# Second bias of the routed tiles added by VectorE instead of two matmuls, and an altered order of routing, turns and end

## The chip, the cores and the metric

The kernel runs on one core of one Trainium2 chip. The metric is the device time of one execution in microseconds. The core has a TensorE (matmuls and transposes), a VectorE (DVE), a ScalarE (ACT), a GpSimd (POOL) and a SyncE (SP), each with an instruction queue of its own, and 16 DMA engines. They wait for each other by semaphores.

## The reference

32 sequences of 256 tokens with 128 features go through a layer norm; the sum of the input, an attention with 16 heads and a mixture of experts is the output. `xn` is the normalised input.

```
x  = source                                    # (32, 256, 128)
xn = layernorm(x)
# attention: 16 heads of 64; note that the softmax runs over the queries (axis 2)
q, k, v = xn @ Wq + bq, xn @ Wk + bk, xn @ Wv + bv
attn = softmax(q k^T / 8 + causal mask, axis=queries)
y1 = concat(attn @ v) @ Wc + bc
# experts: 8 routed, the best 2 of each token, and 1 shared
scores = softmax(xn @ gate_w.T);  idx = top2(scores + gate_b);  cw = scores at idx
h1, h3 = xn @ w1[e].T + b1[e], xn @ w3[e].T + b3[e]
g, l = split of h1 * h3 (even, odd);  a = min(g, 7) * sigmoid(1.702 g) * (clip(l, -7, 7) + 1)
y2 = sum over the 2 experts of cw * (a @ w2[e].T + b2[e])  +  the same with the shared weights, unweighted
out = x + y1 + y2
```

## The kernel before

**Turns.** All engines run the same loop, `dstep(k)` for k = 0 to 127 and a few more to drain. Turn k handles 4 of the 16 heads of sequence b = k // 4; d = k % 4. TensorE's turn is: scores of k, values of k-2, projections of q and k for k+1 (banks `p_qk` and `p_v`), output projection of k-2 (added up in `p_acc`), projection of v for k, and pieces of other work between. All banks of PSUM are in use, so each piece waits until another engine has emptied its bank.

**Experts.** A `Duo` is a pair of 128-token tiles that goes through a swiglu unit in one turn. Duos with d = 0 are the 256 tokens of a sequence for the shared expert, in every fourth turn. From sequence 7 to 30 the turns with d = 1, 2, 3 take duos of routed tiles: 72 of them, `u.r` their number. A unit takes several turns. GpSimd gathers the tile's tokens two turns ahead (`gather`), TensorE turns them (`turn_xu`), multiplies in two halves in bank `p_h` (`unit_in`, the second half overwrites the first, so it waits for `hgl_done`), VectorE and ACT make the activation (`unit_product`, clips, tanh, `unit_gate`, `unit_linear`), TensorE multiplies by w2 in turn k+2 (`unit_out`). Of a routed duo that goes to `p_qk`, the bias `b2` of the expert is added by one more matmul per tile (a matrix `ones2` with two rows of ones against `b2r`, high and low part), ACT scales it by the token's weight into `yu` in turn k+3 (`weigh`), and GpSimd adds the tile's rows to `sum_dram` by an indirect DMA (`add_tile`). Weights of an expert are found by a register that TensorE loads from `tile_expert` (`load_experts`, line 928).

**Sums.** `sum_dram` starts as a copy of the input. Tiles and sequences are added one after another: every addition waits until the one before has landed (`before_add`). A sequence (`yout`, written by `finish` from `p_acc` in VectorE's turn 4b+5) is added in GpSimd's turn 4b+6. At the end SP copies `sum_dram` to the output in three pieces, the last two when the additions are done.

**Routing.** The 64 tiles of tokens are normalised and turned in 16 groups of 4 (`group_turns`: the turn at whose end TensorE turns the group, `turn_xn`); ACT and VectorE split it in a high and a low part (`split_xnT`), TensorE makes the gate's logits in the turn after (`gate`), VectorE sums them (`sum_logits`). All of this uses `p_h`, like the units. After 8 groups the first half of the tokens is routed, after 16 the second: softmax, choice of two experts (`choose`), a count of the tokens of each expert by two matmuls (`count_tokens`), places (`place`, `place_choice`), in the turns of `max_at` to `place_second_at`. VectorE waits after each of these 52 operations for its end (`then`). GpSimd scatters token numbers and weights to `slots_dram` by 64 indirect DMAs for each half, a few in each turn (`scatters_at`).
`w13_turns` and `w2_turns` are turns in which an expert's weights are turned in `p_o`.

VectorE's turn is: masks with maxima in four parts (the first two of 128x256, the last two of 128x128 operations), between them the first product of the unit, then the second product, `split_xu`, clips, `sum_logits`, weights' split, statistics (turns 0 to 4), routing, `invert_denom`, `scale_values`, `finish`, and the two last operations of the unit.

## Time and profile before

| | us |
|---|---|
| three timed runs | 1158.5, 1153.83, 1164.24 |
| their median | 1158.5 |
| the profiled execution | 1151.21 |
| its span in the trace | 1149.2 |
| TensorE busy | 1089.8 (95%) |
| VectorE, ACT, GpSimd busy | 740.3, 865.0, 587.4 |
| mean granted clock of TensorE | 0.983 of full |

The span is the time from the first to the last instruction of the trace. Busy time of TensorE counts matmuls with modelled ends that overlap; a gap between them is idle time. Register, branch and semaphore instructions are not counted as busy. A granted clock of 1 is 2.4 GHz, of 0.5 is 1.2 GHz.

### The profile page before, as it was taken

The page shows a single profiled execution, that of the slowest core. Times are in us where ns is not written, and L with a number is a line of the kernel's source. Part 1 is how long each engine was busy: PE and PEld are TensorE (multiplying, and loading weights), DVE is VectorE, ACT ScalarE, POOL GpSimd, SP SyncE. Part 2 cuts the span into 40 slices and gives each one's busy share as a digit, 9 for nine tenths or more (in the row PEclk, how much of TensorE's full clock was granted, in tenths as well). Part 3 has the DMA queues.
Part 4 walks back from the last instruction along what each step waited for, and adds up shares of the span by engine and source line. Part 5 has one row for each costly group of instructions (what it writes and reads, how often), then busy time and mean ns, then how long its engine had stood idle before and what let it go on. Part 6 is the DMA issues. An engine that isn't in the chain of part 4 may idle for free.

```text
span 1149.2 us, 29218 instructions
## 1 busy us (share of the span) xinstructions
PE 1089.8 (95%) x9216; PEld 955.3 (83%) x9216; DVE 740.3 (64%) x3358; ACT 865.0 (75%) x3118; POOL 587.4 (51%) x562
## 2 busy tenths in 40 slices
PE   3899989988899999999999999999999999999995
PEld 1778877877788888888888888888888888888884
DVE  6666776676766666666666566666666666666662
ACT  2677757676687887887877787878878878878784
POOL 2322127775356766677665555454454554454532
PEclk9899989998899999999999999999999999999998
DMA  9565414211122222122222222422222222222213
GB/s 240 166 218 161 116 23 117 85 34 27 18 31 38 40 35 36 25 41 38 37 36 41 31 39 41 108 41 39 35 27 39 40 38 37 38 29 34 40 18 90
DMA packets 91297, 68.01 MB, mean 59 GB/s; under 512 B 17822, under 2 KB 84819, under 8 KB 91004
## 3 DMA queue, kind: packets, MB, share of 16 engines
q0 software_dynamic: 38208, 23.38, 16.5%
q1 hardware_dynamic: 44620, 38.57, 11.3%
q10 hardware_dynamic: 8320, 4.19, 1.5%
q8 instruction: 79, 1.29, 0.5%
q14 instruction: 70, 0.57, 0.2%
HBM read 39.45 MB, written 35.01 MB: 65 GB/s over the span
## 4 chain that ended last, share of the span: by engine, by line
PE 58%; DMA 13%; POOL 9%; issue 9%; DVE 5%; ACT 4%; SPq 1%; POOLq 0%; DVEq 0%; ACTq 0%
DMA sum_dram<-yu,slots 12%; PE p_o L904 10%; PE p_sa L849 6%; PE p_acc L918 6%; PE p_h L750 4%; PE p_v L750 3%; PE p_v L752 3%; PE p_v L751 3%; PE p_sk L854 3%; POOL xu L545 3%; POOL slots_dram L534 3%; ACT probs L656 3%; PE p_h L752 3%; PE p_h L751 3%; POOL sum_dram L558 2%
## 5 line engine op out<-in xcount | busy, mean ns | idle before, releaser
L656 ACT ACTIVATE probs<-masked_s,neg_max 128x256 f32<-128x256 f32 (+1 forms) x1024 | 450.7, 447 | 0.2 <-DVE neg_max L1219 0.2
L558 POOL DMA_INDIRECT sum_dram<-yu,slots x144 | 229.8, 1596 | 260.8 <-DMA sum_dram<-yu,slots 129.1
L1248 DVE TENSOR_TENSOR hgl<-p_h,h 128x256 f32<-128x256 f32 x208 | 88.2, 424 | 222.5 <-ACT h L676 220.8
L676 ACT ACTIVATE h<-p_h 128x256 f32<-128x256 f32 x208 | 77.8, 374 | 165.7 <-PE p_h L752 165.7
L656 ACT ACTIVATION_READ_ACCUMULATOR probs<-masked_s,neg_max 128x1 f32 x1024 | 197.8, 193 | 0.0
L904 PE MATMUL p_o<-probs,vs 128*64 128x256 f32 (+1 forms) x2048 | 196.7, 335 | 0.6 <-DVE w L1081 0.6
L904 PEld LDWEIGHTS p_o<-probs,vs 128*64 128x64 f32 x2048 | 128.0, 138 | 55.2 <-issue 2.8
L854 PE MATMUL p_sk<-qk 64*128 64x128 f32 x1024 | 171.6, 289 | 0.0
L545 POOL DMA_INDIRECT xu<-xn_dram,slots x144 | 144.6, 1004 | 49.3 <-issue 42.9
L854 PEld LDWEIGHTS p_sk<-qk 64*128 64x128 f32 x1024 | 145.2, 190 | 5.5
L534 POOL DMA_INDIRECT slots_dram<-pairs,slot_row x128 | 127.3, 994 | 41.4 <-issue 37.2
L849 PE MATMUL p_sa<-qk 64*128 64x256 f32 x512 | 147.8, 410 | 0.6 <-issue 0.6
L918 PEld LDWEIGHTS p_acc<-wc,headsT 128*128 128x128 f32 x1024 | 133.3, 192 | 12.0 <-ACT headsT L667 3.1
L918 PE MATMUL p_acc<-wc,headsT 128*128 128x128 f32 x1024 | 136.8, 277 | 2.3 <-ACT headsT L667 2.3
L849 PE MATMUL p_sb<-qk 64*128 64x256 f32 x512 | 134.1, 383 | 0.0
L1219 DVE CUSTOM_DVE_ANT_0 masked_s<-p_sk,mask 128x128 f32<-128x128 f32 x512 | 117.6, 285 | 0.0
L667 ACT ACTIVATE headsT<-p_o 128x512 f32<-128x512 f32 x128 | 76.1, 594 | 47.4 <-PE p_o L904 47.4
L564 POOL DMA_DIRECT2D sum_dram<-yout x32 | 41.0, 1282 | 129.8 <-DVE yout L1275 68.6
L1219 DVE CUSTOM_DVE_ANT_0 masked_s<-p_sa,mask 128x256 f32<-128x256 f32 x256 | 97.4, 418 | 4.0 <-PE p_sa L849 3.9
L849 PEld LDWEIGHTS p_sa<-qk 64*128 64x128 f32 x512 | 87.6, 190 | 13.7 <-issue 4.3
L1219 DVE CUSTOM_DVE_ANT_0 masked_s<-p_sb,mask 128x256 f32<-128x256 f32 x256 | 97.2, 417 | 0.2
L1228 DVE RECIPROCAL rdenom<-denom 128x8 f32<-128x8 f32 x128 | 25.9, 203 | 106.0 <-ACT probs L656 105.7
(197 smaller groups left out, 2790.2 us busy)
## 6 DMA issues: line engine op xcount, KB each, us to landing
xnT_dram<-xnT SPq DMA_DIRECT2D x32, 256.0 KB, 2.6
xT<-xnT_dram SPq DMA_DIRECT2D x30, 256.0 KB, 2.6
xg<-in_L_attn_source SPq DMA_DIRECT2D x16, 256.0 KB, 3.3
xs<-in_L_attn_source ACTq DMA_DIRECT2D x8, 512.0 KB, 6.3
xn_dram<-xg SPq DMA_DIRECT2D x16, 256.0 KB, 3.5
sum_dram<-yout POOLq DMA_DIRECT2D x32, 128.0 KB
xu<-xn_dram,slots POOLq DMA_INDIRECT x144
sum_dram<-yu,slots POOLq DMA_INDIRECT x144
```

Source lines behind the costliest of these rows:

```text
L534: pool.indirect_dma_start(out=slots_dram[h][:, :], out_offset=bass.IndirectOffsetOnAxis(ap=slot_row[:, h, c, t:t + 1], axis=0), in_=pairs[ ...
L545: pool.indirect_dma_start(out=xu[:, u.r % 2, i, :], out_offset=None, in_=xn_dram[:, :], in_offset=bass.IndirectOffsetOnAxis(ap=slots[:, t, ...
L558: pool.indirect_dma_start(out=sum_dram[:, :], out_offset=bass.IndirectOffsetOnAxis(ap=slots[:, 2 * u.r + i, 0:1].bitcast(U32), axis=0), in ...
L656: ins = act.activation(probs[:, k % 2, x, hh, cols], masked_s[:, x, hh, cols], ACT.Exp, bias=neg_max[:, x, hh, kt:kt + 1], scale=-1.0, acc ...
L676: act.activation(h3[:, i, :], p_h[:, 2 * P:4 * P], ACT.Copy).then_inc(h3_ready, 1)
L750: pe.matmul(dst, stat[0], mov[0], start=start, stop=False, **kw)
L849: return pe.matmul(p_s[hh][:, x * L:(x + 1) * L], qk[rows, x, 1, 0:P], qk[rows, x, 0, :], start=True, stop=True, skip_group_check=True)
L854: return pe.matmul(p_sk[:, (2 * hh + x) * P:(2 * hh + x + 1) * P], qk[rows, x, 1, P:L], qk[rows, x, 0, P:L], start=True, stop=True, skip_g ...
L904: ins = pe.matmul(p_o[rows, x * L + kt * P:(x + 1) * L], vs[:, k % 2, kt, x * P + DK * hh:x * P + DK * (hh + 1)], probs[:, k % 2, x, hh, Q ...
L918: ins = pe.matmul(p_acc[:, tt * P:(tt + 1) * P], headsT[:, k % 2, x * L + tt * P:x * L + (tt + 1) * P], wc[:, 2 * d + x, :], start=(d == 0 ...
L1219: ins = dve.tensor_tensor_reduce(out=masked_s[:, x, hh, cols], in0=scores, in1=mask[:, 0:QCOLS[kt]], scale=-SCALE, scalar=-MASKED, op0=ALU ...
L1248: dve.tensor_tensor(hgl[:, i, :], p_h[:, 0:2 * P], h3[:, i, :], ALU.mult).then_inc(hgl_done, 1)
```

## The change

- **Second bias.** `ones2`, `b2r`, the split of the bias and the two bias matmuls of a routed duo are gone. `b2` of all experts is loaded once, the same in all partitions (`b2_all`, in SP's turn 20). ACT weighs the tile as before; then VectorE, in turn k+3 ahead of `invert_denom`, loads the number of the expert into a register for each tile and adds weight x bias to `yu` (`add_bias`). `yu` has three buffers instead of two. GpSimd adds the tile a turn later, in k+4.
- **Sequences.** Sequence b is added in GpSimd's turn 4(b+2), where no tiles are added; sequence 30 in turn 126; sequence 31 not at all.
- **End.** SP loads the rows of the last sequence from `sum_dram` when all additions are done, VectorE adds the bias (`base_of_last`) and `finish(31)` adds that to `p_acc`; SP stores the result to the output.
- **Turns.** Groups are turned in other turns, such that none is turned in one with d = 0 (but the first); a gate in a turn with d = 0 stands at that turn's end and is summed by VectorE a turn later. A unit's first half in such a turn waits for the split of the group. VectorE splits a group after its first mask part instead of after its second. Weights w13 are turned in turns 4, 8, 12, 16, 20, 22, 23, 24.
- **Routing.** The second half is one turn earlier. The count stands after the values of turns 13 and 25 instead of at the end of turns 12 and 25. Of the choice, only what the count needs stays ahead of `invert_denom` and `scale_values`; weighing, token places and tile numbers come after.
- GpSimd scatters (3, 1, 2, 1) slots of the second half by k % 4 instead of (1, 1, 2, 3).

```diff
+def seq_added_at(k, end):
+
+    if k == DS * (end - 1) + 2:
+        return end - 2
+    return k // DS - 2 if k % DS == 0 and 0 <= k // DS - 2 < end - 2 else None
...
-    RT_CHOSEN, RT_COUNTED, RT_FIRST, RT_STEPS = 25, 37, 43, 52
-    adds_of_tile, adds_of_seq = order_of_adds(B)
+    RT_CHOSEN, RT_COUNTED, RT_FIRST, RT_STEPS = 21, 37, 43, 52
...
-        group_turns = (0, 1, 2, 4, 5, 6, 8, 9, 10, 14, 16, 17, 18, 20, 21)
-        w13_turns = (3, 6, 7, 10, 15, 19, 22, 23)
+        last_in = sem("last_in")
+        last_based = sem("last_based")
+
+        group_turns = (0, 1, 2, 3, 5, 6, 7, 9, 10, 11, 14, 15, 17, 18, 19)
+        w13_turns = (4, 8, 12, 16, 20, 22, 23, 24)
         w2_turns = (26, 27)
-        max_at, softmax_at, first_at, second_at = (9, 22), (10, 23), (11, 24), (12, 25)
-        count_at, place_at, place_first_at, place_second_at = (12, 25), (13, 26), (14, 27), (15, 28)
+        max_at, softmax_at, first_at, second_at = (9, 21), (10, 22), (11, 23), (12, 24)
+        count_at, place_at, place_first_at, place_second_at = (13, 25), (13, 25), (14, 26), (15, 27)
+        def summed_at(k):
+            late = group_at(k - 2) if k % DS == 1 else None
+            now = group_at(k - 1) if k % DS else None
+            return [g for g in (late, now) if g is not None]
...
-            return (1, 1, 2, 3)[k % DS] if k >= DS * FIRST_R + 1 else 0
+            return (3, 1, 2, 1)[k % DS] if k >= DS * FIRST_R + 1 else 0
...
+                if k == DS * FIRST_R - 8:
+                    sp.dma_start(b2_all[:, :], b2.rearrange("e (a d) -> a (e d)", a=1).to_broadcast([P, E * P])).then_inc(bias_in, 16)
...
-            sp.wait_ge(added, 16 * (adds_of_seq[END_R - 1] + 1))
+            sp.wait_ge(added, 16 * adds)
+            sp.dma_start(last_sum[:, :, :], sum_dram[END_R * L:TOKENS].rearrange("(t p) d -> p t d", p=P)).then_inc(last_in, 16)
             copy_out(TOKENS // HALVES, END_R * L)
-            sp.wait_ge(added, 16 * (adds_of_seq[B - 1] + 1))
-            copy_out(END_R * L, TOKENS)
+            sp.wait_ge(y_ready, B)
+            sp.dma_start(out_rows[END_R * L:TOKENS].rearrange("(t p) d -> p t d", p=P), yout[(B - 1) % 2][:, :, :]).then_inc(out_stored, 16)
...
-                    if duo(k - 3).routed:
-                        add_tile(duo(k - 3), i)
+                    if duo(k - 4).routed:
+                        add_tile(duo(k - 4), i)
-                if k % DS == 2 and k > DS:
-                    add_seq(k // DS - 1)
+                if seq_added_at(k, B) is not None:
+                    add_seq(seq_added_at(k, B))
...
-                    if u.r >= 2:
-                        act.wait_ge(added, 16 * (adds_of_tile[u.r - 2, i] + 1))
-                    act.activation(yu[:, u.r % 2, i, :], p_qk[:, i * P:(i + 1) * P], ACT.Copy, scale=weight_of_tile(2 * u.r + i)).then_inc(yu_ready, 1)
+                    if u.r >= 3:
+                        act.wait_ge(added, 16 * (adds_of_tile[u.r - 3, i] + 1))
+                    act.activation(yu[:, u.r % 3, i, :], p_qk[:, i * P:(i + 1) * P], ACT.Copy, scale=weight_of_tile(2 * u.r + i)).then_inc(y_weighed, 1)
...
+            def gate(g, k):
                 pe.wait_ge(xnT_lo, g + 1)
+                pe.wait_ge(hgl_done, units_to(k))
...
+                        pe.wait_ge(y_weighed, 2 * u.r + 2)
...
+                    if group_at(k - 1) is not None:
+                        pe.wait_ge(xnT_lo, group_at(k - 1) + 1)
...
-                    pe.matmul(p_qk[:, i * P:(i + 1) * P], aT[:, u.n % 2, i, :], w2T[:, where[i]], start=(i == 0), stop=False, skip_group_check=True)
-                for i in range(2):
-                    ins = pe.matmul(p_qk[:, i * P:(i + 1) * P], ones2[:, :], b2r[:, where[i]], start=False, stop=True, skip_group_check=True)
+                    ins = pe.matmul(p_qk[:, i * P:(i + 1) * P], aT[:, u.n % 2, i, :], w2T[:, where[i]], start=True, stop=True, skip_group_check=True)
...
                 values(k - 2)
+                for h in range(HALVES):
+                    if k == count_at[h]:
+                        count_tokens(h, k)
...
-                if group_at(k - 1) is not None:
-                    gate(group_at(k - 1))
+                if group_at(k - 1) is not None and k % DS:
+                    gate(group_at(k - 1), k)
...
+                if group_at(k - 1) is not None and k % DS == 0:
+                    gate(group_at(k - 1), k)
...
+            def weigh_choice(h, c):
...
+            def add_bias(u):
+                if u.r == 0:
+                    dve.wait_ge(bias_in, 16)
+                for i in range(2):
+                    t = 2 * u.r + i
+                    e = dve.value_load(tile_expert[0:1, t:t + 1], min_val=0, max_val=E - 1)
+                    dve.wait_ge(y_weighed, t + 1)
+                    dve.scalar_tensor_tensor(out=yu[:, u.r % 3, i, :], in0=b2_all[:, bass.ds(e * P, P)], scalar=weight_of_tile(t),
+                                             in1=yu[:, u.r % 3, i, :], op0=ALU.mult, op1=ALU.add).then_inc(yu_ready, 1)
+
             def finish(b):
...
-                dve.tensor_tensor(yout[b % 2][:, :, :], p_acc[:, 0:L].rearrange("p (t d) -> p t d", t=KT),
-                                  out_bias[:, 2, :].unsqueeze(1).to_broadcast([P, KT, P]), ALU.add).then_inc(y_ready, 1)
+                base = out_bias[:, 2, :].unsqueeze(1).to_broadcast([P, KT, P])
+                if b == B - 1:
+                    dve.wait_ge(last_based, 1)
+                    base = last_sum[:, :, :]
+                dve.tensor_tensor(yout[b % 2][:, :, :], p_acc[:, 0:L].rearrange("p (t d) -> p t d", t=KT), base, ALU.add).then_inc(y_ready, 1)
...
+            def base_of_last():
+                dve.wait_ge(last_in, 16)
+                dve.tensor_tensor(last_sum[:, :, :], last_sum[:, :, :], out_bias[:, 2, :].unsqueeze(1).to_broadcast([P, KT, P]),
+                                  ALU.add).then_inc(last_based, 1)
 
             def dstep(k):
                 u = duo(k)
                 mask_and_max(k, 0)
+                if group_at(k - 1) is not None:
+                    split_xnT(group_at(k - 1))
                 if u.there:
                     unit_product(u, 0)
                 mask_and_max(k, 1)
-                if group_at(k - 1) is not None:
-                    split_xnT(group_at(k - 1))
                 mask_and_max(k, 2)
                 mask_and_max(k, 3)
                 if u.there:
@@ -1292,8 +1310,8 @@
                 if u.there:
                     unit_clip(u)
                     unit_clip_linear(u)
-                if group_at(k - 1) is not None:
-                    sum_logits(group_at(k - 1))
+                for g in summed_at(k):
+                    sum_logits(g)
                 if at(w13_turns, k) is not None:
                     split_w13(at(w13_turns, k), p_o)
                 g = stats_at(k)
@@ -1310,18 +1328,32 @@
                     if k == softmax_at[h]:
                         gate_softmax(h)
                     if k == first_at[h]:
-                        choose_first(h)
+                        choose(h, 0)
                     if k == second_at[h]:
-                        choose_second(h)
+                        choose(h, 1)
+                        sum_choices(h)
                     if k == place_at[h]:
-                        place(h)
+                        place_tiles(h)
+                    if k == place_second_at[h]:
+                        place_choice(h, 1)
+                if duo(k - 3).routed:
+                    add_bias(duo(k - 3))
+                invert_denom(k)
+                scale_values(k)
+                for h in range(HALVES):
+                    if k == first_at[h]:
+                        weigh_choice(h, 0)
+                    if k == second_at[h]:
+                        weigh_choice(h, 1)
+                    if k == place_at[h]:
+                        place_tokens(h)
                     if k == place_first_at[h]:
-                        place_first(h)
+                        place_choice(h, 0)
                         assert steps_done[0] == RT_STEPS * h + RT_FIRST, steps_done[0]
                     if k == place_second_at[h]:
-                        place_second(h)
-                invert_denom(k)
-                scale_values(k)
+                        number_tiles(h)
+                if k == LAST + 1:
+                    base_of_last()
                 if k > DS and k % DS == 1:
                     finish(k // DS - 1)
                 if u.there:
```

## Rows read from the trace of the kernel before

**Rows 1.** The page: busy time, share of the span and instructions of each engine.

```profile
PE 1089.8 (95%) x9216; PEld 955.3 (83%) x9216; DVE 740.3 (64%) x3358; ACT 865.0 (75%) x3118; POOL 587.4 (51%) x562
```

**Rows 2.** Stages by window: length, busy us (count) of PE, PEld, DVE, ACT, POOL; clock; DMA share; GB/s.

```profile
127.30:184.10 56.80, 48.56 (x399) 41.18 (x398) 42.67 (x176) 35.07 (x127) 15.98 (x22) 0.94 0.21 55
...
233.20:300.40 67.20, 56.34 (x451) 48.63 (x450) 47.79 (x201) 42.54 (x153) 38.33 (x39) 0.90 0.09 19
300.40:625.90 325.50, 324.89 (x2773) 287.37 (x2772) 212.14 (x951) 260.73 (x954) 213.96 (x178) 1.00 0.24 34
625.90:1105.10 479.20, 478.48 (x4089) 423.32 (x4088) 311.20 (x1401) 386.65 (x1415) 236.90 (x183) 1.00 0.26 41
```

**Rows 3.** Waits of PE from 32 to 330 us: total, times, longest.

```profile
PE p_h L815 <- DVE chosen L1153: 10.0, 2, 5.7
PE p_h L796 <- DVE hgl L1248: 6.9, 4, 3.2
PE p_v L750 <- DVE vs L1237: 6.3, 3, 2.9
```

**Rows 4.** Timeline of PE, 600 to 618 us: start, us, line, tiles.

```profile
608.33 0.61 PE L973 MATMUL p_qk<-w2T,aT 128*128 x4
...
609.04 0.48 PE L849 MATMUL p_sa<-qk 64*128 64x256 f32 x1
...
616.97 0.61 PE L965 MATMUL p_acc<-w2T,aT 128*128 128x128 f32 x4
617.51 0.48 PE L849 MATMUL p_sa<-qk 64*128 64x256 f32 x1
```

**Rows 5.** Instructions of line 928 (register loads): ns min/median/max, first and last start.

```profile
L928 PEldq TENSOR_LOAD <-tile_expert x144: 294/298/489, 284.6 to 1095.2; - x144
L928 PEldq FUSED_REGOPS  x144: 151/151/165, 285.1 to 1095.6; - x144
```

**Rows 6.** Timeline of DVE, 763 to 800 us; idle time before in brackets.

```profile
776.58 0.42 DVE L1248 TENSOR_TENSOR hgl<-p_h,h 128x256 f32<-128x256 f32 x1 [0.21 <-ACT h L676]
...
781.60 0.28 DVE L1255 TENSOR_SCALAR lclip<-hgl 128x256 f32<-128x256 f32 x1
782.59 0.20 DVE L1228 RECIPROCAL rdenom<-denom 128x8 f32<-128x8 f32 x1 [0.70 <-ACT probs L656]
...
785.24 0.42 DVE L1248 TENSOR_TENSOR hgl<-p_h,h 128x256 f32<-128x256 f32 x1
```

**Rows 7.** Timeline of PEld (weight loads), 763 to 800 us.

```profile
777.26 0.19 PEld L750 LDWEIGHTS p_h<-w,xuT 128*128 128x128 f32 x1
...
785.90 0.19 PEld L750 LDWEIGHTS p_h<-w,xuT 128*128 128x128 f32 x1
```

**Rows 8.** Timeline of DVE, 143 to 154 us: masks, then count.

```profile
150.87 0.42 DVE L1219 CUSTOM_DVE_ANT_0 masked_s<-p_sa,mask 128x256 f32<-128x256 f32 x1 [1.31 <-PE p_sa L849]
...
153.27 0.42 DVE L1160 COPY count<-p_h 128x256 f32<-128x256 f32 x1
```

**Rows 9.** Timeline of POOL, 520 to 600 us: two additions of sequences.

```profile
557.38 1.30 POOL L564 DMA_DIRECT2D sum_dram<-yout  x1 [1.03 <-DMA sum_dram<-yu,slots]
...
592.66 1.30 POOL L564 DMA_DIRECT2D sum_dram<-yout  x1 [1.25 <-DMA sum_dram<-yu,slots]
```

**Rows 10.** Timeline of POOL, 1105 to 1150 us: last additions.

```profile
1107.62 1.67 POOL L558 DMA_INDIRECT sum_dram<-yu,slots  x1 [7.68 <-ACT yu L695]
...
1132.52 1.27 POOL L564 DMA_DIRECT2D sum_dram<-yout  x1 [2.85 <-issue]
```

**Rows 11.** Timeline of DVE, 1112 to 1124 us.

```profile
1115.23 0.20 DVE L1228 RECIPROCAL rdenom<-denom 128x8 f32<-128x8 f32 x1 [0.85 <-ACT probs L656]
```

**Rows 12.** DMA issues: out of sum_dram, KB, us to landing.

```profile
out<-sum_dram SPq DMA_DIRECT2D x1, 1920.0 KB, 7.6
...
out<-sum_dram SPq DMA_DIRECT2D x1, 128.0 KB, 2.3
```

**Rows 13.** Timeline of SP, 1120 to 1150 us: the last two copies.

```profile
1136.04 9.51 SPq L413 DMA_DIRECT2D out<-sum_dram  x2
```

More of the change, by code:

```diff
@@ L50, in order_of_adds @@
     for k in range(DS * end + 3):
-        if Duo(k - 3, end).routed:
+        if Duo(k - 4, end).routed:
             for i in range(2):
-                of_tile[Duo(k - 3, end).r, i] = n
+                of_tile[Duo(k - 4, end).r, i] = n
                 n += 1
-        if k % DS == 2 and k > DS:
-            of_seq[k // DS - 1] = n
+        b = seq_added_at(k, end)
+        if b is not None:
+            of_seq[b] = n
             n += 1
-    return of_tile, of_seq
+    return of_tile, of_seq, n
 def build(nc, source, Wq, bq, Wk, bk, Wv, bv, Wc, bc, gate_w, gate_b, w1, b1, w3, b3, w2, b2,
@@ L121, in build @@
         qkv_bias = [sb(f"qkv_bias{k}", [3, H * DK], F32R if k else F32) for k in range(3)]
-        b2r = sb("b2r", [P, NE * P], F32R)
+        b2_all = sb("b2_all", [P, E * P])
         gate_bb = sb("gate_bb", [P, E])
@@ L127, in build @@
         bias13_raw = sb("bias13_raw", [2 * NE, 2 * P])
-        bias2 = [sb(f"bias2_{k}", [NE, P], F32R if k else F32) for k in range(3)]
         xs = sb("xs", [P, XS, 2 * GROUP, P])
@@ L384, in _ @@
                 sp.dma_start(wqkv[part][ROW:P, :, :].bitcast(F32), qkv_bias[1 + part][:, :].bitcast(F32)).then_inc(qkv_bias_in, 16)
-            sp.wait_ge(zeroed, 1)
-            sp.wait_ge(bias_hi, 1)
-            sp.wait_ge(bias_lo, 1)
-            for part, row in enumerate((0, 32)):
-                sp.dma_start(b2r[row:row + 1, :].bitcast(F32).rearrange("p (e d) -> p e d", e=NE), bias2[1 + part][:, :].bitcast(F32)).then_inc(bias_in, 16)
             sp.wait_ge(zeroed_dve, 1)
@@ L476, in _ @@
         def _(pool):
-            pool.memset(b2r[:, :].bitcast(F32), 0.0).then_inc(zeroed, 1)
             pool.memset(ident[:, :], 0.0).then_inc(zeroed, 1)
@@ L558, in add_tile @@
                 pool.indirect_dma_start(out=sum_dram[:, :], out_offset=bass.IndirectOffsetOnAxis(ap=slots[:, 2 * u.r + i, 0:1].bitcast(U32), axis=0),
-                                        in_=yu[:, u.r % 2, i, :], in_offset=None, compute_op=ALU.add).then_inc(added, 16)
+                                        in_=yu[:, u.r % 3, i, :], in_offset=None, compute_op=ALU.add).then_inc(added, 16)
             def add_seq(b):
@@ L797, in turn_xn @@
                 ins.then_inc(xnT_done, 1)
-            def gate(g):
+            def gate(g, k):
                 pe.wait_ge(xnT_lo, g + 1)
+                pe.wait_ge(hgl_done, units_to(k))
                 for t in range(GROUP):
@@ L1007, in dstep @@
                     unit_out(duo(k - 2), k)
+                if group_at(k - 1) is not None and k % DS == 0:
+                    gate(group_at(k - 1), k)
                 if group_at(k) is not None:
                     turn_xn(group_at(k), k)
-                for h in range(HALVES):
-                    if k == count_at[h]:
-                        count_tokens(h, k)
             turn_xn(0, 0)
@@ L1019, in _ @@
             pe.wait_ge(weights_ready, 3)
-            gate(0)
-            pe.wait_ge(bias_in, 16 * 2)
+            gate(0, -1)
             pe.wait_ge(small_in, 16 * SMALL)
@@ L1029, in _ @@
             dve.memset(zeros[:, :], 0.0).then_inc(zeroed_dve, 1)
-            dve.memset(ones2[:, :].bitcast(F32), 0.0).then_inc(zeroed_dve, 1)
-            dve.wait_ge(zeroed_dve, 2)
-            for row in (0, 32):
-                dve.memset(ones2[row:row + 1, :].bitcast(F32), 1.0)
             dve.memset(ones[:, :].bitcast(F32), 1.0)
```

35 lines of the change are left out of this document (11 added, 24 removed).

## The prediction

> **What bounds the kernel now.** I read the page first: TensorE is busy for 1089.8 of 1149.2 us [rows 1]. Then I cut the span into stages. From 300.4 to 1105.1 us, where routed tiles run, TensorE is busy for 803.4 of 804.7 us [rows 2], at full clock. The matmul times show the same thing with more detail: four turns take about 34.2 us and repeat to within hundredths. So in this stage only matmul time, or a new wait longer than the slack of its chain, moves the end. Ahead of it, from 127.3 to 184.1 and from 233.2 to 300.4 us, TensorE idles for 8.2 and 10.9 us at a granted clock of 0.94 and 0.90 [rows 2]. What ends the idle time there is VectorE: the two counts wait 10.0 us for `chosen`, the turning of normalised groups 6.9 us for `hgl`, V projections 6.3 us for `vs` [rows 3]. The tail is a third stage with its own chain (below). The profiled execution took 1151.2 us, 2.0 more than its span; the median of the three timed runs is 1158.5, 7.3 above it. I make the sum on the span and put the difference on the median.
>
> **1. The bias matmuls go (72 turns).** A turn that ends in a routed output has the last of four w2 passes, then two bias matmuls; the next turn's scores begin 0.71 us after the first w2 matmul (608.33 to 609.04). A turn that ends in a shared output has the same four passes without bias: 0.54 us (616.97 to 617.51) [rows 4]. So two bias matmuls cost 0.17 us. 72 x 0.17 = 12.2 us, or 0.5 us in each of 24 sequences. That is the ceiling of this part.
>
> **2. VectorE gets two additions and two register loads.** `add_bias` stands between the clips and `invert_denom` in turns with k%4 = 0, 1, 2. An addition of 128 columns takes about 0.2 us at its pitch (half of a 128x256 operation's 0.42 us). The loads are new on VectorE. On TensorE's sequencer one is a load of 0.30 us and a register operation of 0.15 us [rows 5]; with the gaps between them I put it at 0.65 us, an estimate, and add 0.1 us for the address of the slice: 0.75 us a tile. No row shows one on VectorE, so bounds: at best the loads hide entirely behind queued operations (TensorE's 144 do: they leave no gap that costs in [rows 4]) and only 0.4 us of data work stays, less than the idle 0.70 us ahead of `rdenom`, so delay 0; at worst each takes 1.0 us. In a typical turn `lclip` starts at 781.60 and `rdenom` at 782.59, after 0.70 us of idle time that ACT's exponentials end [rows 6]. If the first load starts with `lclip`, `rdenom` comes two loads and one addition later: middle 1.7 us, so 0.7 late; worst 2.2 us, so 1.2 late. I take 0.7: TensorE's own load is the nearest row.
>
> Who waits for that? `rdenom`, `vs`, `tg`, `act_a` and the next turn's first masks move by the delay. `vs` has 1.8 us of room and `act_a` 3 us by the same timelines. The tight one is `hgl` of the next turn's first unit half: in a turn with k%4 = 2 it starts at 785.24 and ends at 785.66 [rows 6], and the weights of the second half, which overwrite its bank, load at 785.90 [rows 7]. With 0.08 us for the signal that is 0.16 us of room, with no idle time ahead of `hgl`, since `finish` stands there. In a turn with k%4 = 1 it is 0.18 and 0.21 us of idle time [rows 6, 7]; in k%4 = 3 0.18 and about 0.1. Since the turns k%4 = 0 and 1 also get 0.17 us shorter on TensorE, the rooms become 0.22, 0 and 0.3 us. A stall in one turn gives the next chain the same time back, so the stalls are 0.7-0.22 = 0.48; 0.7-0-0.48 = 0.22; 0.7-0.3-0.22 = 0.18, of which the last is half covered by masks that start earlier: 0.1. Together 0.8 against 0.5 gained: +0.3, or +7 us over 24 sequences. At delay 0.5 it would be 0.28+0.22+0 = 0.5: nothing won, nothing lost; that is where the sign turns.
>
> Of the load's length: what a row shows is TensorE's, above. The Trainium skill, Advanced Engine Details and Errata, Clock Domains, gives VectorE's sequencer 0.96 GHz against 1.2 for TensorE's; by it 0.65 us would be some 0.81, the delay 1.0, and the sum some 18 us more than with 0.7. No row of this trace shows it.
>
> **3. Routing and turns.** I followed TensorE and VectorE through the routing turns by adding the durations of their operations in the new order; [rows 8] has the piece that decides. Before, the count at the end of turn 12 waits 5.7 us for `chosen` [rows 3]. Afterwards weighing and copies (1.3 us) come after it, so `chosen` is there 1.3 us sooner, and the count stands in turn 13 behind scores and values, some 3 us later. But group 10 is now turned in turn 11, its gate stands at the end of turn 12, and `sum_logits` for it in VectorE's turn 13 behind all eight masks. The count waits for `gates_before(13)`, so for that sum. From `chosen`: `rdenom` and `vs` 0.9, weighing 1.3, `tg` and `act_a` 0.9, masks 2.4 (150.87 to 153.27 [rows 8]), sum 0.2: 5.7 us. The wait stays 5 to 6 us; it has a new cause. To this come waits of the shared unit for `xnT_lo` in turns 4, 8, 12, 16, 20, where the first mask of VectorE starts 2.8 to 4 us into TensorE's turn and mask and split take 1.3, against 3.0 us at which the unit wants it: 1 to 2 us each, less 1.4 us of a gate wait in turn 5 and 0.7 in turn 1 that go. I come to +4 us up to 184 us with one drop of the clock counted (3.4 us), as now, and another near turn 16 (1.7). From 184 to 233 two gates, a turn of a group and one w13 turn have left for earlier: -2.8, +1.2 for turn 20.
> The second half is better placed: the first choice in turn 23, which has no unit, instead of 24; number_tiles in 27 instead of 28. The waits in turn 25, 2.9 us for `vs` and 4.3 (10.0 less 5.7) for `chosen` [rows 3], shrink to about 0.9 and 1.3, and that of turn 29 for `vs` (2 us) vanishes, and with them their half-clock stretches: turns 23 to 29 took 67.2 us [rows 2] and come to 57.4 by the same adding up. -9.8, of which I give back 2 for masks of turns 26 and 27 that come late and the clock. Sum of the front: +4 +1 (turns 4 and 8) -1.6 -7.8 = -4.4, say -4. Fewer DMAs and memsets ahead of the weights: -0.3.
> GpSimd: its sequence additions are 35.3 us apart (557.38 to 592.66 [rows 9]) while h1's slots are scattered, against 34.2 of TensorE; it falls behind until turns 64 and 68 wait for `xu`, about 2 us together. With sequences in the turns without tiles I add up 34.8: -1.5. The move of tile additions one turn back is covered by the third `yu` buffer.
>
> **4. The end.** Seven additions run one after another at 4.1 us, from 1107.62 on; the last is issued at 1132.52 [rows 10] and has landed at 1136.04. The first starts when ACT has weighed tile pair 121. Now it needs `add_bias` in VectorE's turn 124, which stands ahead of the `rdenom` at 1115.23 [rows 11]; so the chain starts at 1115.5, 7.9 us later, and lands at 1143.9. Last sequence is no longer added but its sum is loaded: that saves an addition (4.5 us) behind `yout`. But the large copy of 1920 KB waits for all additions too: 1143.9 + 0.5 (behind the small load) + 7.6 [rows 12] = 1152.0, where now the copy starts at 1136.04 [rows 13], and the last store, whose 0.5 us of issue ends at 1145.55, lands at 1145.05 + 2.3 = 1147.4. The small path (2.5 load, 0.9 adding, 2.3 store) ends before it, at 1150. So +4.6 us: the shorter end is hidden by the copy. Bounds: -3.3 if the chain did not shift (the copy would land at 1144.1); +6.
>
> **Sum.** -0.3 -4 +7 -1.5 +4.6 = +5.8 us: span 1155, profiled execution 1157, median 1164.3. A measurement of this kernel can tell 1%, 11.6 us; by that it is no change.
>
> **Rivals.**
> A, the loads hide completely: VectorE's sequencer takes the loads while earlier operations run, as TensorE's does [rows 5], and 0.70 us of idle time [rows 6] takes the additions. Against it: `split_xu`, queued just ahead, waits for ACT, so little can be done early. Then part 2 costs nothing and 12 us come through: -0.3 -4 -12 -1.5 +4.6 = -13.2, 1145.
> B, slower: in VectorE's turns k%4 = 0, 1, 2 the two loads stand behind `lclip` at 0.9 us each, between my middle and my worst. It decides from a delay of 0.5 us. At 2 x 0.9 + 0.2 - 0.99 = 1.0: 0.78 + 0.22 + 0.48 = 1.48, less 0.5: 0.98 a sequence, +24; with the rest -0.3 -4 -1.5 +4.6 it is +23, 1181. At the worst load, delay 1.2, it is 9 us more, 1190. For it: rooms of 0 to 0.3 us; against: stalls may overlap more than I let them. The clock ratio of the Trainium skill's page named above, Advanced Engine Details and Errata, would lead to this rival.
> C, the change does not do what it says for routing: the wait at the count grows and VectorE, 42.7 us busy of the 56.8 from 127.3 us on [rows 2], stays late through turns 14 to 16; the front is +8 instead of -4: 1176.
>
> **How the numbers follow.** Forecast 0.45, A 0.20, B 0.25, C 0.10. The forecast's own range is 1152 to 1175 (delay 0.4 to 0.85, front +-5). The range reaches to A and past B: 1145 to 1184. Faster by over 1% (below 1147): A, 0.2. Within: most of the forecast, 0.45. Slower: B, C, 0.35.
>
> **What would show it.** In the profile after: no matmul at p_qk<-b2r; turns of 8.43 to 8.8 us, with an idle or late weight load for the second unit half in k%4 = 1 and 2; a loaded register on VectorE's queue and the start of the two additions against `lclip`; `rdenom` with no idle time ahead of it; a count in turn 13 that waits for `logits`; no wait for `vs` in turns 25 and 29; the seven last additions starting near 1115, and the out copy after them as the last thing. Wrong I would be if the routed stage shrinks by over 8 us (loads hidden) or if the tail is shorter.

## The result, and the profile after

The changed kernel takes 1150.2 us (median of ten runs, 1147.8 to 1153.3) against 1159.3 for the kernel before in the same session: ratio 0.993, 95% interval 0.991 to 0.996. That is a gain of 0.7%, small but clear of the noise, and inside the 1% that I called no change; the time forecast was 1164.3, a small loss. The range held the time, the sign was wrong. The profiled execution took 1150.6 us with a span of 1148.6; of before it took 1151.2 with a span of 1149.2. So the two profiled executions differ by 0.6 us and the medians by 9. Both facts need an explanation.

I cut both spans at the same turns (a turn starts with its first score matmul, `p_sa`, on TensorE's timeline). Lengths in us; "end" runs from turn 124 to the end of the span:

| kernel | to turn 0 | 0-11 | 12-16 | 17-22 | 23-29 | 30-71 | 72-123 | end | span |
|---|---|---|---|---|---|---|---|---|---|
| before | 32.0 | 102.5 | 49.5 | 49.1 | 67.3 | 360.7 | 444.0 | 44.1 | 1149.2 |
| after | 33.0 | 104.3 | 56.2 | 47.1 | 60.5 | 357.0 | 441.9 | 48.6 | 1148.6 |
| difference | +1.0 | +1.8 | +6.7 | -2.0 | -6.8 | -3.7 | -2.1 | +4.5 | -0.6 |

The stages by window, turns 11 to 16, 23 to 29, 30 to 71 and 72 to 123 (columns as in [rows 2], which has the first two for before):

```profile
129.80:193.50 63.70, 52.41 (x421) 46.18 (x420) 43.21 (x176) 36.51 (x128) 17.97 (x27) 0.89 0.31 84
240.60:301.10 60.50, 53.83 (x455) 46.46 (x454) 47.41 (x198) 42.91 (x153) 37.20 (x39) 0.97 0.12 25
301.10:658.10 357.00, 356.07 (x3003) 311.24 (x3002) 250.30 (x1111) 289.25 (x1059) 231.28 (x192) 1.00 0.25 35
658.10:1100.00 441.90, 440.72 (x3720) 385.39 (x3718) 308.21 (x1378) 359.25 (x1317) 220.95 (x168) 1.00 0.27 41
```

The first routing stretch is worse: 63.7 us at a granted clock of 0.89 where it was 56.8 at 0.94. The second is better: 60.5 at 0.97 for 67.2 at 0.90. In the routed stage (the last two rows) TensorE now idles for 2.1 us in 799. TensorE's waits from 32 to 330 us, to hold against [rows 3]:

```profile
PE p_h L824 <- DVE logits L1205: 5.8, 1, 5.8
PE p_h L758 <- DVE xnT L1105: 4.4, 4, 2.1
...
PE p_v L758 <- DVE vs L1237: 0.4, 1, 0.4
```

The count no longer waits for `chosen` twice (10.0 us) but once for `logits` (5.8 us); the shared unit has new waits for `xnT`; the wait of the values for `vs` fell from 6.3 to 0.4 us.

A turn that ends in a routed output, on TensorE's timeline (before: [rows 4]):

```profile
606.68 0.61 PE L984 MATMUL p_qk<-w2T,aT 128*128 x4
607.22 0.48 PE L858 MATMUL p_sa<-qk 64*128 64x256 f32 x1
```

The scores start 0.54 us after the first w2 matmul; it was 0.71. The bias matmuls were worth 0.17 us a turn, as worked out. What VectorE has in their place: the instructions of the register load on its own sequencer (min/median/max ns, first and last start), of all 144 loads and then of the two loads of one turn, and VectorE's timeline through that turn, the third of a sequence (k%4 = 2; VectorE before: [rows 6]):

```profile
L1276 DVEq TENSOR_LOAD <-tile_expert x144: 297/301/559, 327.2 to 1120.2; - x144
L1276 DVEq FUSED_REGOPS  x144: 190/190/216, 327.8 to 1120.6; - x144
...
L1276 DVEq TENSOR_LOAD <-tile_expert x1: 310/310/310, 752.0 to 752.0; - x1
...
L1276 DVEq TENSOR_LOAD <-tile_expert x1: 300/300/300, 752.8 to 752.8; - x1
```

```profile
751.46 0.42 DVE L1248 TENSOR_TENSOR hgl<-p_h,h 128x256 f32<-128x256 f32 x1 [1.54 <-ACT h L684]
752.00 0.42 DVE L1243 TENSOR_TENSOR xuT<-p_o,xuT 128x256 fp32r<-128x256 f32 x1
752.34 0.28 DVE L1252 TENSOR_SCALAR gmin<-hgl 128x256 f32<-128x256 f32 x1
752.54 0.29 DVE L1255 TENSOR_SCALAR lclip<-hgl 128x256 f32<-128x256 f32 x1
752.77 0.35 DVE L1278 SCALAR_TENSOR_TENSOR yu<-b_all,slots,yu 128x128 f32<-128x128 f32 x1
753.54 0.35 DVE L1278 SCALAR_TENSOR_TENSOR yu<-b_all,slots,yu 128x128 f32<-128x128 f32 x1 [0.42 <-issue]
753.81 0.20 DVE L1228 RECIPROCAL rdenom<-denom 128x8 f32<-128x8 f32 x1
```

The first addition starts 0.23 us after `lclip`, back to back. Its load has already run: it starts at 752.0 us together with `split_xu` (the line that writes `xuT`), and ends before the clips do. In 69 of the 72 turns it starts 0.02 us behind the start of `split_xu`, some 0.5 us ahead of `lclip` (the last three turns have no `split_xu`); it never starts in a wait of VectorE, not even in the 1.5 to 2.0 us for which `hgl` waits just ahead. Only the second load shows. It starts at 752.8, with the first addition, and the second addition follows that one by 0.77 us, with 0.42 us of idle time that the view puts down to "issue". From `lclip` to `rdenom` are 1.27 us, where it was 0.99 [rows 6]: the delay is 0.28 us in this turn, and by the same reading in most first and second turns (six turns between 320 and 1100 us show 0.6, unexplained). TensorE pays in one turn of four. Its weight loads for the two halves of the unit, in a second turn and then in a third, and VectorE's `hgl` of the first half in that third turn:

```profile
737.62 0.19 PEld L758 LDWEIGHTS p_h<-w,xuT 128*128 128x128 f32 x1 [0.17 <-issue]
...
739.76 0.19 PEld L758 LDWEIGHTS p_h<-w,xuT 128*128 128x128 f32 x1
...
746.10 0.19 PEld L758 LDWEIGHTS p_h<-w,xuT 128*128 128x128 f32 x1 [0.17 <-issue]
...
748.52 0.19 PEld L758 LDWEIGHTS p_h<-w,xuT 128*128 128x128 f32 x1 [0.25 <-issue]
```

```profile
747.97 0.42 DVE L1248 TENSOR_TENSOR hgl<-p_h,h 128x256 f32<-128x256 f32 x1
```

From the first half's to the second's are 2.14 us, then 2.42 with an idle gap: the stall is 0.28 us. `hgl` ends at 748.39, 0.13 us ahead of the weights that overwrite its bank; before, 0.24 us lay between the two [rows 6, 7]. Steady turns take 8.45, 8.48, 8.77 and 8.24 us, together 33.9 to 34.0; before, they took 34.15. So 0.2 us a sequence were won.

The end, on GpSimd's queue (before: [rows 10]) and on SP's (before: [rows 13]):

```profile
1110.21 1.68 POOL L566 DMA_INDIRECT sum_dram<-yu,slots  x1 [7.91 <-DVE yu L1278]
1115.17 1.63 POOL L566 DMA_INDIRECT sum_dram<-yu,slots  x1 [3.28 <-DVE yu L1278]
...
1131.37 1.66 POOL L566 DMA_INDIRECT sum_dram<-yu,slots  x1 [2.99 <-DMA sum_dram<-yout]
1135.49 1.56 POOL L566 DMA_INDIRECT sum_dram<-yu,slots  x1 [2.47 <-DMA sum_dram<-yu,slots]
```

```profile
1138.75 0.37 SPq L477 DMA_DIRECT2D last_sum<-sum_dram  x1
1139.17 0.51 SPq L419 DMA_DIRECT2D out<-sum_dram  x1
1141.85 0.40 SPq L480 DMA_DIRECT2D out<-yout  x1
```

The chain of seven additions now waits for VectorE's biased `yu`, its last one has landed at 1138.75, and the large copy is issued at 1139.17, 3.1 us later than before. From the start of the last matmul to the end of the span are 14.5 us, where it was 9.7; every such length below is measured in this way.

### The profile page after: what moved, and what is told of

Read it like the earlier page. It is cut to its first block, busy times and chain, and to the rows that moved or that the text cites. A ratio compares the mean times of both kernels' runs of the same rounds, so it can differ in the third digit from the quotient of the medians.

```text
span 1148.6 us, 29511 instructions
## 1 busy us (share of the span) xinstructions
PE 1081.3 (94%) x9072; PEld 941.0 (82%) x9072; DVE 775.8 (68%) x3498; ACT 865.9 (75%) x3118; POOL 588.6 (51%) x560
## 3 DMA queue, kind: packets, MB, share of 16 engines
q8 instruction: 77, 1.26, 0.5%
## 4 chain that ended last, share of the span: by engine, by line
PE 78%; DVE 7%; ACT 7%; issue 3%; DMA 3%; SPq 1%; DVEq 0%; POOL 0%; ACTq 0%; POOLq 0%
PE p_o L913 13%; PE p_acc L927 8%; PE p_sa L858 8%; PE p_h L758 6%; ACT probs L664 5%; PE p_v L758 4%; PE p_v L760 4%; PE p_v L759 4%; PE p_h L760 4%; PE p_h L759 4%; PE p_sk L863 4%; PE p_qk L984 3%; PE p_sb L858 2%; PE p_qk L758 2%; PE p_qk L759 2%
## 5 line engine op out<-in xcount | busy, mean ns | idle before, releaser
L913 PEld LDWEIGHTS p_o<-probs,vs 128*64 128x64 f32 x2048 | 127.2, 136 | 56.1 <-issue 3.4
L675 ACT ACTIVATE headsT<-p_o 128x512 f32<-128x512 f32 x128 | 76.1, 595 | 31.8 <-PE p_o L913 31.8
L652 ACT ACTIVATE qk<-p_qk 128x512 f32<-128x512 f32 x128 | 76.6, 599 | 21.8 <-PE p_qk L760 21.6
L1237 DVE TENSOR_TENSOR vs<-p_v,rdenom 128x512 f32<-128x512 f32 x128 | 88.5, 691 | 4.4
```

Source lines behind the costliest of these rows:

```text
L913: ins = pe.matmul(p_o[rows, x * L + kt * P:(x + 1) * L], vs[:, k % 2, kt, x * P + DK * hh:x * P + DK * (hh + 1)], probs[:, k % 2, x, hh, Q ...
```

## The experiments

Experiments 1 to 4 were timed in one session and 5 to 8 in another, each beside the kernel before (1157.4 and 1156.0 us there); ratios are to that. Two theories were to be told apart. Mine after the result: the gain in the routed stage is the bias matmuls' 0.5 us a sequence less a small delay that VectorE's loads make; the front gives and takes; the end costs 4.5 us; and the rest of the median's gain is GpSimd, which in the kernel before falls behind in some turns, more in most executions than in the profiled one. The rival: the bias part gave it all.

**1. The kernel before again, no edit.**

> The kernel before, unchanged, for a second profiled execution and for the noise of the comparison. Theory T1: the executions of the kernel before differ by how late GpSimd's gathers are in turns 30 to 70; then the stage from turn 30 to turn 72 differs between this profile and the first (361.6 us there), and the other stages by under 2 us. Rival T2: they differ in the routing turns 0 to 29 (268.4 us in the first profile, from the first scores to turn 30) by the length of half-clock stretches. Ratio 1.000 within 0.4%.

Measured: 1155.6 us against 1157.4, ratio 1.000 (0.998 to 1.002). The profiled execution took 1155.7 us, 4.5 more than the first. Its stages are 31.9, 102.5, 49.5, 49.1, 67.3, **365.7**, 444.1, 43.7: all the difference (5.0 us) stands in turns 30 to 71. TensorE's waits from 520 to 660 us:

```profile
PE p_o L958 <- DMA xu<-xn_dram,slots: 4.9, 3, 1.8
PE p_sa L849 <- issue: 1.1, 4, 0.4
```

It waits for gathered tiles. A third profile of the same kernel (experiment 8) took 1153.5 us and waits there for 1.4 us. So the first profiled execution, on which my sum was made, was a lucky one in this stage: it is 2.1 us longer than 10.5 sequences of 34.15, where the others lose 7.1 and 3.0.

**2. The order of the additions alone, in the kernel before** (sequences' additions where no tile is added, a third `yu`, the slots' scattering moved to match):

```
-                    if duo(k - 3).routed:
-                        add_tile(duo(k - 3), i)
+                    if duo(k - 4).routed:
+                        add_tile(duo(k - 4), i)
...
-                if k % DS == 2 and k > DS:
-                    add_seq(k // DS - 1)
+                if seq_added_at(k, B) is not None:
+                    add_seq(seq_added_at(k, B))
```

> The kernel before with nothing but the altered additions: tiles a turn later with a third yu buffer, sequences in the turns with k%4 = 0, scatters 3, 1, 2, 1. T1 (the difference of the medians, 9 us, is GpSimd's lateness): ratio 0.993 to 0.996, no wait for xu in turns 30 to 70, routed turns of 8.63/8.63/8.47/8.43 us throughout. T2 (routing or clock): ratio 0.999 to 1.001.

Measured: 1151.5 us, ratio 0.995 (0.994 to 0.997), which is 5.7 us. Turns 30 to 71 take 358.4 us, every sequence 34.15, and from 520 to 660 us TensorE has no wait for `xu`. This one edit brings about as much as the whole change (8 us by its ratio; the intervals overlap).

**3. The changed kernel with the bias back in two matmuls**, the load and the addition taken from VectorE:

```
-                    ins = pe.matmul(p_qk[:, i * P:(i + 1) * P], aT[:, u.n % 2, i, :], w2T[:, where[i]], start=True, stop=True, skip_group_check=True)
+                    pe.matmul(p_qk[:, i * P:(i + 1) * P], aT[:, u.n % 2, i, :], w2T[:, where[i]], start=(i == 0), stop=False, skip_group_check=True)
+                for i in range(2):
+                    ins = pe.matmul(p_qk[:, i * P:(i + 1) * P], ones2[:, :], b2r[:, where[i]], start=False, stop=True, skip_group_check=True)
...
-                if duo(k - 3).routed:
-                    add_bias(duo(k - 3))
```

> The changed kernel with the second bias by two matmuls again, and yu ready when ACT has weighed it; all else as changed. In the changed kernel a sequence of routed turns takes 33.95 us against 34.16. If the bias part brings that 0.2 us alone: sequences of 34.16 us here, 4.5 us more in this stage, but the last seven additions start some 3 us earlier and the end comes 3 us earlier: in all 1 to 2 us slower than the changed kernel, ratio to the kernel before 0.994 to 0.995. If the median's gain of 9 us comes from the bias part, the ratio is 0.999 to 1.001.

Measured: 1147.7 us, ratio 0.992 (0.991 to 0.994). Without its most laborious part the change is as good as with it; so the rival, that the bias part gave it all, falls. Stages 32.0, 102.3, 56.1, 47.1, 59.9, 358.9, 444.0, 41.3. Against the changed kernel the turns 30 to 123 cost 4.0 us more (4.5 were expected) and the end 7.3 less (3 were expected). The end is where the bias hurts. GpSimd's last addition here, and SP's last transfers (`raw` holds what is `last_sum` elsewhere):

```profile
1128.98 1.56 POOL L577 DMA_INDIRECT sum_dram<-yu,slots  x1 [2.39 <-DMA sum_dram<-yu,slots]
```

```profile
1132.17 0.37 SPq L487 DMA_DIRECT2D raw<-sum_dram  x1
1132.60 0.68 SPq L431 DMA_DIRECT2D out<-sum_dram  x1
```

With its last matmul 0.8 us later than in the changed kernel, the copy goes out 6.6 us earlier. From the last matmul to the end of the span are 6.9 us, against 9.7 before and 14.5 after: the new end by itself saves 2.7, and the bias ahead of `rdenom` costs 7.6.

**4. The changed kernel with the bias in VectorE's gap**, behind the masks and ahead of the second `hgl`, for which the changed kernel's VectorE waits idle (1.54 us in the rows above):

```
                 mask_and_max(k, 3)
+                if duo(k - 3).routed:
+                    add_bias(duo(k - 3))
                 if u.there:
                     unit_product(u, 1)
...
-                if duo(k - 3).routed:
-                    add_bias(duo(k - 3))
                 invert_denom(k)
```

> The changed kernel with the two additions and register loads moved ahead of the unit's second product, where VectorE idles 2.0 us for ACT. If the delay of rdenom (0.45 us) is what makes turns with k%4 = 2 take 8.77 us: they fall to 8.47, a sequence to 33.66, 0.3 x 24 = 7 us less, and the last additions start 2 to 3 us earlier: 9 to 10 us less than the changed kernel, ratio 0.984 to 0.986. If the stall has another cause: ratio 0.991 to 0.993.

Measured: 1138.9 us, ratio 0.986 (0.983 to 0.988). A turn on VectorE:

```profile
767.53 0.20 DVE L1228 RECIPROCAL rdenom<-denom 128x8 f32<-128x8 f32 x1 [0.71 <-ACT probs L664]
...
771.83 0.35 DVE L1278 SCALAR_TENSOR_TENSOR yu<-b_all,slots,yu 128x128 f32<-128x128 f32 x1
772.41 0.35 DVE L1278 SCALAR_TENSOR_TENSOR yu<-b_all,slots,yu 128x128 f32<-128x128 f32 x1 [0.23 <-issue]
773.90 0.42 DVE L1248 TENSOR_TENSOR hgl<-p_h,h 128x256 f32<-128x256 f32 x1 [1.14 <-ACT h L684]
```

`rdenom` has its 0.71 us of idle time ahead of it again, and 1.14 us are left ahead of `hgl`. Sequences take 33.67 us, a few up to 33.75: the whole 0.5 us of the bias matmuls comes through. `yu` is complete before `rdenom` of its turn, so the end is shorter too: 9.5 us from the last matmul to the end. The place of the additions was worth some 9 us by the two ratios, which are from two sessions, and 11 by the two profiled spans (1148.6 and 1137.4), between two kernels with the same work.

**5. Beside it, one sum moved.** The count's wait of 5.8 us was told in the prediction, with its chain. Here the sum that it waits for is made a turn earlier:

```
-            late = group_at(k - 2) if k % DS == 1 else None
+            late = group_at(k - 2) if k % DS == 1 and k != 13 else None
...
                 scale_values(k)
+                if k == 12:
+                    sum_logits(group_at(11))
```

> The version with the bias in VectorE's gap, and beside it one sum moved: the gate logits that TensorE makes at the end of turn 12 are summed by VectorE in turn 12, right behind the scaling of the values, and no longer in turn 13 behind the masks. The theory that TensorE's wait of 6.06 us ahead of the count of turn 13 is a wait for that sum alone expects 1.0 to 1.5 us there (what the last piece of the choices leaves), the 6.8 us at half clock near 158 gone or shorter, and 4 to 6 us less than the version without it: ratio 0.980 to 0.982 against the kernel before. The rival, that VectorE's queue is what fills turns 12 and 13 and the wait only moves to the next thing that it makes (the tile numbers, the masks), expects the same stretch to turn 17 within 1.5 us, and a ratio of 0.984 to 0.987.

Measured: 1133.8 us, ratio 0.982 (0.979 to 0.984). That interval just overlaps the one of experiment 4, so the gain rests on the stage, which the edit changes, and not on the ratios. The count on TensorE, in experiment 4 and then here, each with the projection behind it:

```profile
160.95 0.55 PE L824 MATMUL p_h<-chosen,before 128*128 128x256 f32 x1 [6.06 <-DVE logits L1205]
...
161.51 0.41 PE L758 MATMUL p_qk<-xT,wqkv 128*128 128x256 f32 x1
161.73 0.41 PE L759 MATMUL p_qk<-xT,wqkv 128*128 128x256 f32 x1
```

```profile
153.03 0.36 PE L824 MATMUL p_h<-chosen,before 128*128 128x256 f32 x1 [1.01 <-DVE logits L1205]
...
153.34 0.28 PE L758 MATMUL p_qk<-xT,wqkv 128*128 128x256 f32 x1
153.46 0.28 PE L759 MATMUL p_qk<-xT,wqkv 128*128 128x256 f32 x1
```

The idle time fell from 6.06 to 1.01 us. And the projection's matmuls follow each other at 0.12 us where they did at 0.22: after the long wait TensorE ran at the lower of its two clock levels, 1.2 GHz (granted clock 0.50 from 161.5 to 164 us), after the short one at 2.4 (granted clock 1.00 from 153.3 to 156 us). Turns 12 to 16 of the two kernels:

```profile
138.60:195.00 56.40, 44.74 (x353) 39.35 (x352) 37.84 (x152) 31.75 (x115) 16.24 (x22) 0.88 0.26 73
```

```profile
136.00:186.30 50.30, 43.06 (x351) 37.49 (x350) 37.34 (x152) 31.82 (x114) 16.10 (x22) 0.93 0.29 82
```

6.1 us less: 5 of the wait, and the rest fits the clock (mean 0.88, then 0.93). The wait did not pass to another step, so the rival of this experiment falls.

**6. Beside it, a shorter chain at the end.** Sequence 30 isn't added by GpSimd; its sum is loaded with the last one's, and two stores write them:

```
-    if k == DS * (end - 1) + 2:
-        return end - 2
...
-            copy_out(TOKENS // HALVES, END_R * L)
+            copy_out(TOKENS // HALVES, (B - 2) * L)
+            for b in (B - 2, B - 1):
...
+                dve.tensor_tensor(yout[B % 2][:, :, :], yout[B % 2][:, :, :], last_sum[:, 0], ALU.add).then_inc(last_based, 1)
```

> The version with the early sum, and beside it sequence 30 isn't added by GpSimd either: its sum is loaded with that of sequence 31, VectorE adds both, and two stores write them. The theory that the end is set by GpSimd's chain of adds at about 4.1 us each, and then by the 1.9 MB copy ahead of the last store, expects the last two adds 4.1 us earlier, the copy issued about 4 us ahead of TensorE's last matmul in place of 0.5 us behind it, and 3 to 4.5 us less at the end: from last matmul to end of span 9.5 us before, 5 to 6.5 us now, ratio 0.976 to 0.979. The rival, that the adds are paced by the yields and not by one another, expects the copy issued as late as before and no gain, with 0.4 us lost to the second store.

Measured: 1130.0 us, ratio 0.978 (0.976 to 0.979); in the same session experiment 5 has 1133.8. The two profiled spans differ by only 0.4 us (1129.2 and 1128.8), since turns 0 to 11 took 102.3 us in the one and 104.3 in the other; the end is compared by itself. The last addition, the copy and the stores:

```profile
1114.75 1.55 POOL L568 DMA_INDIRECT sum_dram<-yu,slots  x1 [2.37 <-DMA sum_dram<-yu,slots]
```

```profile
1117.93 0.37 SPq L475 DMA_DIRECT2D last_sum<-sum_dram  x1
1118.35 0.51 SPq L417 DMA_DIRECT2D out<-sum_dram  x1
1121.71 0.91 SPq L482 DMA_DIRECT2D out<-yout  x2
```

The last matmul starts at 1121.1. The last addition starts 6.3 us ahead of it (2.7 in experiment 5), the copy 2.7 us ahead (1.2 behind it), as the chain theory says. Last matmul to end: 7.7 us for 10.2, so 2.5 of the 3 to 4.5 expected. The rest stays with the stores. They are issued while the 1792 KB of the copy are under way (7.3 us), and land 4.3 and 6.2 us after their issue, the second of them 2.7 us behind the copy. That the copy holds them up is argued, not shown: no run has a store from `yout` without one. The 2.3 us of [rows 12] are of 128 KB copied out of `sum_dram` with no other transfer in flight. This is the fastest version.

**7. The changed kernel without the register loads**, so that every routed tile is given the bias of expert 0:

```
-                    e = dve.value_load(tile_expert[0:1, t:t + 1], min_val=0, max_val=E - 1)
...
-in0=b2_all[:, bass.ds(e * P, P)]
+in0=b2_all[:, 0:P]
```

> The changed kernel, with VectorE's register loads left out: every routed tile is given the second bias of expert 0, whichever expert it has. It prices the loads by themselves. The theory that the loads delay the reciprocal by about 0.45 us a turn and stall TensorE in the third turn of each sequence only expects steady turns of 8.45 to 8.50 us throughout (third turn 8.77 before), 33.67 to 33.75 us a sequence in place of 33.95, and some 1142 to 1144 us. If not the loads but the two additions of 0.2 to 0.25 us each delay it, the third turn stays at 8.7 or more.

Measured: 1146.0 us in one run. Outside turns 64 to 71 the sequences take 33.67 to 33.74 us, the third turn 8.52 in place of 8.77. 33.67 is what experiment 4 has, and `rdenom` is again 0.99 us behind `lclip`; so the two additions alone cost TensorE nothing, and the whole stall comes of the loads. The time missed the range by 2 us, for a reason that the table of waits names (TensorE, 570 to 660 us):

```profile
PE p_o L969 <- DMA xu<-xn_dram,slots: 1.5, 1, 1.5
```

With TensorE faster, GpSimd's queue falls behind once more, even in the new order: the sequences around turns 64 to 71 took 34.07 and 35.60 us. Experiments 4 to 6, as fast in their turns, show no such wait in their one profile each; what decides it in an execution stays open.

**8. The kernel before, a third profile.**

> The kernel before once more, for a third profile. The theory that its executions differ in turns 30 to 71 alone, where GpSimd falls behind, expects every stage ahead of turn 30 and from 72 on within 0.5 us of the other two profiles, and turns 30 to 71 anywhere from 358 to 368 us. If the executions differ everywhere, the stages differ by a share of their length.

Measured: 1153.5 us, stages 31.8, 104.9, 49.5, 49.1, 65.8, 361.6, 444.0, 44.7. Turns 30 to 71 lie between the other two. The expectation that the rest stays within 0.5 us held only in part: turns 0 to 11 took 2.4 us more and turns 23 to 29 1.5 less. All of the profiled executions here have either 102 or 104 to 105 us in turns 0 to 11, whichever kernel (the short kind in three of the four made from the kernel before, in two of the six made from the changed one). So the +1.8 in that stage of the table above need not be the change's.

## Why the prediction was wrong

Its sum was made on the span and gave +5.8 us; measured was -0.6. Then 7.3 us were put on top for the median; measured was -0.3. The two errors, 6.4 and 7.6, stand in different places. Term by term, forecast and then measured in the two profiled executions: prelude -0.3, +1.0; front -4, -0.3; loads and bias matmuls +7, -3.7; GpSimd -1.5, -2.1; end +4.6, +4.5. The term that was wrong in kind, and by most, is the loads'.

- **The offset from profile to median.** The prediction took the 7.3 us as constant. They were no fixed cost around the span. About half of them belong to the first kernel's GpSimd queue: its profiled execution lost 2.1 us in turns 30 to 71, two others 7.1 and 3.0 (experiments 1 and 8), and curing that queue alone moved the median by 5.7 us (experiment 2), 3.6 more than this profile had to lose. Up to 2 us more may be turns 0 to 11, which were of the short kind in this profile; the rest is open. The GpSimd step had named the cause, additions 35.3 us apart against TensorE's 34.2, and forecast -1.5; in the two profiled executions it is -2.1, all that was lost before, since the changed kernel has no wait for `xu`. The mechanism was right and its size for this one execution nearly so; what failed is that I did not ask whether a queue that falls behind by 1 us a sequence loses the same in every execution.
- **Part 2, the loads on VectorE (+7).** Measured: -0.2 us in a steady sequence, and -3.7 over turns 30 to 123 (5.8 us less, of which GpSimd's wait is 2.1); experiment 3, against the changed kernel, puts it at 4.0. The failing step is "If the first load starts with `lclip`": it starts with `split_xu`, 0.5 us sooner, so one load shows and not two. The delay is 0.28 us, not 0.7. My price of one load, 0.75 us, was nearly right (additions 0.77 us apart). Put 0.28 into my own rooms of 0.22, 0 and 0.3 us: stalls 0.06, 0.22 and 0, together 0.28 against 0.5, so -0.2 a sequence; that is what the turns show. Rival A spoke of this reason, and I set it aside since `split_xu`, queued just ahead, waits for ACT. That much is so, as the load never starts in a wait; but from the start of `split_xu` to the first addition there are 0.75 us, and that is enough for one load. Rival A was wrong too, with its delay of 0: the second load has nothing to run under. Experiment 7 shows that the loads are the delay, experiment 4 that in the gap they cost nothing.
- **Of the load's length by clock domain.** VectorE's register operation took 190 ns where TensorE's takes 151 [rows 5], 1.26 times as long; the load itself took the same on both, 301 and 298 ns. From one load to the next were 0.78 us on VectorE and 0.65 on TensorE (medians of 72 pairs). The Trainium skill (Advanced Engine Details and Errata, Clock Domains) gives the sequencers 0.96 and 1.2 GHz, a ratio of 1.25: the trace agrees for the register operation and not for the load, so the 0.81 us that I drew from it were a little too long. The delay that I drew from it, 1.0, was wrong for the reason above, since it too counted both loads.
- **The front (-4).** Measured -0.3, with the +1.8 of turns 0 to 11 in it, which may be the difference between executions. The count's wait came at 5.8 us for `logits`, as told (5 to 6). The two waits of the second half shrank as told: -6.8 for -7.8; turns 17 to 22 -2.0 for -1.6. Turns 12 to 16 cost +6.7 where I had +5 for everything up to there. By the granted clock of the windows above, an estimate, the lower level cost 7.0 us in turns 11 to 16 (0.11 of 63.7), where it was 3.4 before (0.06 of 56.8) and I had counted 3.4 + 1.7. Experiment 5 shows that nearly the whole hung on one sum in VectorE's queue: 50.3 us with the sum moved, against 49.5 before.
- **The prelude (-0.3).** +1.0 in this profile, between 31.8 and 34.2 in all of them; the changed kernel and those made from it have 33 to 34.2 except experiment 3 (32.0), which also has before's bias transfers and memsets. What costs 1 to 2 us there was not tried.
- **The end (+4.6).** Measured +4.5, by the mechanism told: `add_bias` ahead of `rdenom`, seven additions in a row, the copy behind them. That the two agree so closely is in part luck: the last store landed 6.4 us after its issue, where I had used 2.3, and it, not the copy, ended last. Experiment 3 shows the parts: -2.7 for the new end, +7.6 for the bias in its place; experiment 6 that the chain of additions was what set it.

So the change is three gains and two losses: GpSimd's order (experiment 2, 0.995), the second half of the routing (-6.8) and the bias matmuls (about -4), against a first half of the routing that takes the second's gain back (+6.7) and an end that takes back that of the bias matmuls (+4.5).

## What to carry to other kernels

A register load cost VectorE here only the part of its 0.77 us that no running instruction covered: put it behind instructions that execute for that long (a wait ahead of them does not count), and put added work in the gap of the engine that receives it rather than ahead of the step that others wait for (some 9 us here, with the same instructions). When a median lies 7 us above its profiled execution, find the stage in which a second profile is longer before adding the difference to a forecast. And at the end of a kernel follow the serial chain of accumulating DMAs: what delays its first link (7.6 us here) or adds one (2.5 us) goes into the end.

## What was not expected of the hardware

- VectorE's register load and its register operations run while earlier instructions of its queue execute, three instructions ahead of their use, but not in a wait: the load started 0.02 us behind `split_xu` in 69 of 72 turns, after `hgl`'s wait of 1.5 to 2.0 us was over, and the first addition 0.23 us after `lclip`; the second, whose load starts with the first, 0.77 us after it.
- Accumulating DMAs from GpSimd, each waiting for the last, stand about 4.1 us apart (1131.37 to 1135.49 us in the changed kernel; 3.7 to 4.5 in the runs here where nothing else held them).
- A 128 KB store behind a copy of 1.8 to 1.9 MB landed 5.8 to 6.4 us after its issue, and the first of the two in experiment 6 after 4.3; a copy of 128 KB with nothing in flight took 2.3.
- A wait of 6 us on TensorE was followed by matmuls at 0.22 us instead of 0.12; a wait of 1 us at the same place was not.
